# Two z products with their tanh and silu moved from quads 11 to 7, x transposed one quad earlier

### What is the reference?

```python
xn = _layernorm(x, ln_g, ln_b)
xn = xn * (1.0 + scale[:, None, :]) + shift[:, None, :]
xz = jnp.einsum('bsd,ed->bse', xn, in_proj_w)
x_in, z = jnp.split(xz, 2, axis=-1)
...
h = h * dA + (dt_t * u_t)[:, :, None] * B_t[:, None, :]   # a scan over 64 steps, 16 states
y = jnp.einsum('bdn,bn->bd', h, C_t)
...
y = jnp.transpose(ys, (1, 0, 2)) + u * D_param
y = y * jax.nn.silu(z)
return jnp.einsum('bsd,ed->bse', y, out_proj_w)
```

### What was edited?

Two z products of tile i+1 (`Z0`, `Z1`) go behind quad 7 instead of quad 11, their tanh and silu go to units 35 and 36 instead of 51 to 53, the row maxima of the scores of pair 5 go from unit 36 to 37, the transposes of the normalised x go behind quad 11 instead of 12 and their evictions to units 53 and 54, and one request for the table with ln (at unit 2) is dropped. Nothing is computed otherwise.

```diff
--- before.py
+++ after.py
@@ -42,14 +42,14 @@
 
 FINISH_AT, STAGED_AT = 2, 3
 OUT_AT = (11, 15)
-SHIFT_AT = (2, 14, 17, 20, 34, 36, 44, 46)
+SHIFT_AT = (2, 14, 17, 20, 34, 37, 44, 46)
 Y_AT = (30, 31, 58, 59)
 YS_AT, YM_AT, HS_AT = 0, 2, (9, 11)
 X1_AT, X1S_AT, X1M_AT = 16, 16, 17
 X_AT, XM_AT, MASK_AT = 23, 29, 51
 V_AT = (18, 21)
 CONV_AT, SILU_AT = (27, 28, 31, 32), (29, 30, 33, 34)
-ZS_AT = (52, 53, 11, 12)
+ZS_AT = (35, 36, 11, 12)
 CAP_AT, STEP_AT = (38, 39, 47, 48), (40, 41, 49, 50)
 
 EXP_AT = (3, 16, 19, 22, 36, 39, 46, 48)
@@ -58,11 +58,11 @@
 H_AT, TH_AT = (7, 7, 8, 8), (9, 10)
 X1R_AT, X1Z_AT = 17, (18, 18, 19, 19)
 MIX_AT = (22, 22, 23, 23)
-XR_AT, XZ_AT, AFFINE_AT = 24, (29, 30, 33, 36), (55, 56)
+XR_AT, XZ_AT, AFFINE_AT = 24, (29, 30, 33, 36), (53, 54)
 Q_AT, K_AT, C_AT = (58, 59), (61, 61), (1, 1, 5, 9)
 PRE_AT, THU_AT = (26, 27, 30, 31), (28, 29, 32, 34)
 KEEP_AT = (53, 54)
-THZ_AT = (51, 52, 11, 12)
+THZ_AT = (35, 36, 11, 12)
 XD_AT, SP_AT, B_AT = 38, (39, 40, 48, 50), (62, 63, 4, 5)
 
 ADD_AT = (53, 54, 59, 60)
@@ -70,9 +70,9 @@
 
 BEHIND = {
     -1: ("S0", "B2", "C2", "B3", "YN"), 0: ("T0", "C3", "Z2", "Z3"), 1: ("OUT", "S1"), 2: ("O", "S2", "V0"), 3: ("S3", "V1", "T1", "X"),
-    4: ("PV0", "T2", "U0"), 5: ("PV1", "U1", "T3", "PV2"), 6: ("U2", "PV3", "U3", "S4"), 7: ("XD", "S5"),
+    4: ("PV0", "T2", "U0"), 5: ("PV1", "U1", "T3", "PV2"), 6: ("U2", "PV3", "U3", "S4"), 7: ("Z0", "XD", "Z1", "S5"),
     8: ("DT0", "T4", "DT1", "PV4", "T5"), 9: ("S6", "S7", "PV5", "DT2"), 10: ("T6", "DT3", "PV6"),
-    11: ("Z0", "T7", "Z1"), 12: ("XN", "PV7", "Q0", "Q1"), 13: ("K0", "K1", "B0"),
+    11: ("T7", "XN"), 12: ("PV7", "Q0", "Q1"), 13: ("K0", "K1", "B0"),
     14: ("B1", "C0", "C1"),
 }
 
@@ -633,7 +633,6 @@
 
             def middle_step(j, products, in_tr, k):
                 if k == YR_AT:
-                    with_log()
                     inverse_deviation(1, j * 2)
                 for s in range(SUB):
                     if k == YZ_AT[s]:
```

### What does the profiler show before the change?

How to read it: one execution, slowest core, us unless ns; L and a number is a source line. 1 busy time by engine, 2 the same in 40 slices (tenths; PEclk the granted TensorE clock), 3 DMA queues, 4 the chain that set the end, 5 groups by cost and what they waited for, 6 DMA issues and landing times.

```text
span 2948.9 us, 38325 instructions
## 1 busy us (share of the span) xinstructions
PE 2134.8 (72%) x10696; PEld 984.2 (33%) x10696; DVE 2574.2 (87%) x3516; ACT 1590.7 (54%) x2836; POOL 2025.4 (69%) x1380
## 2 busy tenths in 40 slices
PE   2877777777777777786777877677877777766553
PEld 2543233243433324333233423334343333422111
DVE  2258999989898998989989898998989899899997
ACT  1356565655556455555645656565554646546542
POOL 0016685968668596776858678595866859678897
PEclk8798787887878778788878878878787887877675
DMA  4023134323323332323332322332332333233340
GB/s 132 8 73 80 50 78 94 93 65 93 82 54 79 93 93 65 80 63 78 86 93 78 80 59 65 91 93 70 88 86 50 79 93 86 65 86 86 85 92 23
DMA packets 167008, 227.41 MB, mean 77 GB/s; under 512 B 31248, under 2 KB 83376, under 8 KB 166896
## 3 DMA queue, kind: packets, MB, share of 16 engines
q1 hardware_dynamic: 166896, 226.27, 31.6%
HBM read 175.24 MB, written 50.99 MB: 77 GB/s over the span
## 4 chain that ended last, share of the span: by engine, by line
POOL 38%; issue 33%; DVE 14%; PE 9%; ACT 5%; SPq 1%; POOLq 1%; DMA 0%; DVEq 0%; ACTq 0%
POOL bu L438 30%; DVE hp L857 5%; POOL hp L447 5%; DVE hp L866 3%; PE front L1080 2%; ACT stage L516 2%; PE front L986 2%; ACT da L611 1%; POOL xt L427 1%; POOL stage L453 1%; POOL gate L460 1%; DVE stats L762 1%; PE front L1018 1%; DVE pre L826 1%; PE front L1014 1%
## 5 line engine op out<-in xcount | busy, mean ns | idle before, releaser
L438 POOL TENSOR_TENSOR bu<-rep,b_rep 128x512 f32<-128x512 f32 x1024 | 1578.8, 1551 | 701.3 <-DVE hp L857 677.8
L857 DVE TENSOR_TENSOR_SCAN hp<-da,bu 128x512 f32<-128x512 f32 x1024 | 1232.5, 1211 | 114.1 <-ACT da L611 96.2
L611 ACT ACTIVATE da<-rep,a_col 128x504 f32<-128x504 f32 x1024 | 697.5, 685 | 546.3 <-DVE hp L857 544.0
L866 DVE TENSOR_TENSOR hp<-hp,c_rep 128x512 f32<-128x512 f32 x832 | 640.7, 772 | 0.0
L1095 PE MATMUL acc<-hp,sel_red 128*32 128x512 f32 x2048 | 364.7, 793 | 258.9 <-DVE hp L866 258.8
L986 PE MATMUL front<-xm,w_in 128*128 128x512 f32 x512 | 318.4, 761 | 36.3 <-ACT stage L516 27.7
L1014 PE MATMUL front<-mask_bias,sel_b 128*128 128x512 f32 x256 | 191.4, 839 | 129.6 <-DVE pre L826 87.5
L447 POOL TENSOR_TENSOR hp<-hp,c_rep 128x512 f32<-128x512 f32 x192 | 256.0, 1333 | 0.0
L1080 PE MATMUL front<-xd,sel_bc 96*128 96x512 f32 x256 | 171.9, 791 | 102.0 <-DVE prob L793 60.4
L453 POOL TENSOR_TENSOR stage<-stage,u 128x512 f32<-128x512 f32 x64 | 102.4, 1600 | 173.3 <-DVE stage L850 173.3
L1018 PEld LDWEIGHTS front<-kk,qh 32*64 32x64 f32 x2048 | 151.8, 172 | 138.1 <-issue 138.1
(11 more groups left out here) (111 smaller groups left out, 2959.8 us busy)
## 6 DMA issues: line engine op xcount, KB each, us to landing
rep<-staged SPq DMA_DIRECT2D x512, 256.0 KB, 6.3
staged<-stage SPq DMA_DIRECT2D x64, 512.0 KB, 4.2
xt<-in_x SPq DMA_DIRECT2D x16, 512.0 KB, 3.8
gate<-gate_rows SPq DMA_DIRECT2D x32, 256.0 KB, 4.0
xz<-in_x SPq DMA_DIRECT2D x16, 512.0 KB
x_rows<-xt SPq DMA_DIRECT2D x16, 512.0 KB, 4.7
x_keep<-x_rows SPq DMA_DIRECT2D x16, 512.0 KB, 4.5
out_x<-gate SPq DMA_DIRECT2D x16, 512.0 KB, 3.2
```

Of the source, the lines that this page charges most:

```text
L438: nc.gpsimd.tensor_tensor(bu[:, k % BU_RING], rep4[:, c % 2, 1, q], b_rep[:, g], ALU.mult).then_inc(bu_ready, 1)
L611: nc.scalar.activation(seqs(da[k % 2][:])[:, :, 1:T], seqs(rep4[:, c % 2, 0, q])[:, :, 1:T], ACT.Exp, scale=a_col[:, u:u + 1]).then_inc(da ...
L857: v.tensor_tensor_scan(hp[:, k % HP_RING], da[k % 2][:], bu[:, k % BU_RING], 0.0, ALU.mult, ALU.add).then_inc(scanned, 1)
L866: v.tensor_tensor(slot, slot, c_rep[:, k // QD % NG], ALU.mult).then_inc(ch_ready, 1)
```

### How long did it take before?

| what | us |
|---|---|
| median of three runs | 2948.61 |
| profiled execution | 2950.68 |
| its span in the trace | 2948.9 |
| VectorE (DVE) busy | 2574.2 (87%) |
| GpSimd (POOL) busy | 2025.4 (69%) |
| ScalarE (ACT) busy | 1590.7 (54%) |
| TensorE (PE) busy | 2134.8 (72%) |
| VectorE's scan waiting for ScalarE's decay, whole span | 96.2 in 96 waits |
| VectorE's silu of z waiting for ScalarE's tanh, whole span | 2.6 in 2 waits |
| VectorE's row maxima of the scores waiting for TensorE, whole span | 43.8 in 18 waits |

### What happened to the run time?

New time over old: 1.0103, so slower.

| | before | after |
|---|---|---|
| median, us | 2948.23 (2947.08 to 2952.14, 4 runs) | 2978.34 (2974.99 to 2985.53, 4 runs) |
| ratio, 95% interval | 1 | 1.0103 (1.008 to 1.0126) |
| profiled execution, us | 2950.68 | 2975.22 |
| its span, us | 2948.9 | 2973.4 |
| VectorE (DVE) busy, us | 2574.2 | 2571.9 |

A forecast was written before the change was run, and what follows sets the result against it. VectorE was taken to set the pace with its own work unchanged, so only its waits counted. The sum was 2948.6 - 2 (loads saved) + 0.5 (new waits), about 2947 us, range 2937 to 2957.

The forecast's parts named there:

- What the change saves: Two of ScalarE's six table loads per tile go, some 41 us over 16 tiles, nearly all idle time: about -2 us.
- a wait of 0.56 us: VectorE's wait at 1586.14, claimed as the only one near the removed loads, ahead of the load and with another cause.
- The handover of the bank to the scores of pair 5: Units 34 to 37: scores start at about 1555.9, end near 1558.0, are read at about 1559.4; 1.4 us to spare.
- New waits: about 0 to +1 us: Waits added by the tighter handover at units 34 to 37, over the whole kernel; entered in the sum as +0.5.
- The way to slower: Half-clock scores take about 4 us, second z product's tanh delays decay 37: 0.8 us in 14 tiles, 2960 us; slower: 0.18.

### Why was the prediction wrong?

A tile's scan has 64 units; in each, ScalarE makes a decay and VectorE scans with it, and the pieces of other tiles stand at fixed units between. Two of these matter here: the scores of pair 5 (of the attention), which TensorE makes, and the first softplus, which ScalarE computes from step sizes that VectorE has capped.

**What the change saves: borne out.** The forecast was that the two table loads removed from units 2 and 51, 41 us of ScalarE's time over the 16 tiles, lie in its idle time and give about 2 us. ScalarE's busy time fell by 42.3 us and the kernel did not get faster. In a kernel otherwise at the time of before (1.0003 times it), putting both loads back as loads of the table already there gave 1.0016 times it, and the intervals overlap. One reading of the forecast was wrong without harm: it called a wait of 0.56 us the only one near these loads, but its view also has the scan at 1633.48 waiting 1.52 us for a decay, 11.5 us behind the second load. With the loads gone, units 0 to 7 took the same time in 12 of 14 tiles.

**The handover of the bank to the scores of pair 5: right in itself.** They were forecast to start 7.25 us behind the scan of unit 34 and to end about 1.4 us before their reader. In the trace they started 7.25 us behind it, ended at 1573.24 and were read at 1574.40, 1.2 us later, and no wait stands ahead of the reader.

**"New waits: about 0 to +1 us", the term for what the change adds: this term failed.** The forecast followed TensorE's slip to the scores and stopped there, and checked only the two readers named in the change. It did not follow the slip one piece further, to the transposes of the probabilities behind it, and it did not look at the remaining table load, the one ahead of the first softplus. The new term is 1.02 to 1.03 us in each of 14 tiles, about 14 us, read at the gap from scan 39 to scan 40.

The main cause, outright: ScalarE works in a fixed order, and ahead of the load of the table with ln stands a copy that waits for TensorE's transposes. With the z products ahead of it TensorE's chain came 2.0 us later, VectorE's only 1.0 us. Before, the load ended at 1562.16 and VectorE's capped step size was ready at 1562.07, so the load was hidden with nothing to spare. After, the step size was ready at about 1578.2 and the load ended at 1579.36. Softplus, the exp of pair 5 and the decay of unit 40 are done in order behind it, and the scan of unit 40 waits 1.16 us instead of 0.21 us in the mean of 15 tiles. Moving this one load ahead of the copy, so that it runs while ScalarE waits for TensorE, brought the changed kernel from 1.0103 to 1.0003 times the kernel before (2954.28 us, where before had 2954.76 us). TensorE's transposes came as late as in the changed kernel (12.34 us behind scan 34), and its mean granted clock was lower (0.765 for 0.785), so TensorE's slip costs next to nothing when the load does not stand behind it. In the kernel before, with z in its old place, moving the same load between exp and ln of that softplus cost 1.28% (2991.46 us), 1.2 us of it in each of 14 tiles at this scan. So the term of the tiles is shown from both sides.

The Trainium skill, "ScalarE: Activation LUTs", section "What ACT_TABLE_LOAD costs", gives 1283 ns for the load plus a drain of about 1380 ns, 2.66 us in all. The trace agrees with the first number (1.28 us in every row). It does not show the second: the load at 1578.08 starts 0.02 us after the instruction ahead of it ends, and the next one starts at 1579.38, 0.02 us after its end. Here the measurement decides, 1.28 us.

**The size.** The 14 us are read directly. The rest of the loss, about 16 us by the medians and about 10 us in the profiled pair (24.5 us of span in all), is not as firmly tied down. It vanished with the load, and two places show in the profiled executions.

The first is the fill of the pipeline, ahead of the first scan, and there the load costs TensorE its clock. The stretch from the copy of `xd` (inputs of B, C and the step sizes), which stands shortly ahead of the load, to the first decay took 35.7 and 35.6 us in two executions of the changed kernel and 28.6 us with the load moved. (Before the change it took 34.4 us, with the z products in it.) Behind the load stand the first softplus and an exp that TensorE needs. TensorE's row after that wait, a later row, and the granted clock of the 13 us from there (columns of the last row: busy and number of PE, weight loads, DVE, ACT, POOL, then the granted clock, as a share of 2.4 GHz, the DMA share and GB/s), in the changed kernel:

```profile
204.83 0.66 PE L1025 MATMUL tr<-ident,prob 128*128 128x128 f32 x4 [2.35 <-ACT prob L522]
...
208.86 2.08 PE L1013 MATMUL front<-mask_bias,sel_b 128*128 128x512 f32 x2
```

```profile
205.00:218.00 13.00, 13.00 (x64) 7.02 (x63) 4.30 (x7) 3.32 (x7) 3.21 (x3) 0.52 0.84 211
```

and with the load moved:

```profile
209.20 0.66 PE L1024 MATMUL tr<-ident,prob 128*128 128x128 f32 x4 [0.94 <-ACT prob L522]
...
211.67 1.12 PE L1012 MATMUL front<-mask_bias,sel_b 128*128 128x512 f32 x2
```

```profile
209.00:222.00 13.00, 10.60 (x110) 6.78 (x110) 7.43 (x13) 7.92 (x15) 6.56 (x7) 1.00 0.80 205
```

After 2.35 us without work TensorE ran at 1.2 GHz, and the same two matmuls took 2.08 us; after 0.94 us it stayed at 2.4 GHz and they took 1.12 us. The load on the way and the slower clock behind it are together worth 7 us. The start of the first scan hides it (235.2 us in the changed kernel, 234.0 us with the load moved), because all that lies ahead of that copy took 5.8 us longer in the second execution. That difference is not the load's: a second execution of the changed kernel had it too, and reached its first scan at 241.5 us.

The second place is unit 18. The waits for TensorE's sum there came to 41.4 us, for 34.7 us before and 36.4 us with the load moved. TensorE spends a part of these waits at half its clock, in both kernels behind 2.63 us without work. The stretch around one of them in the changed kernel, and the same tile with the load moved:

```profile
972.00:988.00 16.00, 12.91 (x69) 7.64 (x70) 11.66 (x23) 7.45 (x13) 10.03 (x8) 0.68 0.39 110
```

```profile
967.00:983.00 16.00, 12.73 (x78) 7.08 (x80) 13.18 (x26) 7.46 (x13) 10.21 (x8) 0.79 0.38 107
```

The wait was 3.67 us at a granted clock of 0.68 and 2.34 us at 0.79. At 0.68 more of the stretch runs at 1.2 GHz and less at 2.4 GHz. Five tiles of the changed kernel had the long wait, two of the kernel before, one with the load moved. Which tiles have it changes between two executions of the same changed kernel (3, 4, 6, 10 and 12 in one, 3, 9, 10, 11 and 12 in the other). What sets it, and why it was commoner in the changed kernel, stays open.

**The way to slower** named in the forecast was half a clock for the scores and the tanh of the second z product holding up the decay of unit 37, 2960 us. The tanh did not hold up a scan. The kind was right (ScalarE's order ahead of a decay), the place and the size were not: the measured 2978 us lies 18 us above it.

### What carries over to other kernels?

On an engine with a fixed order, ask of every instruction that waits for nothing, a table load above all, what gap hides it and how much room it has; here the room was nil, and 1 us of slip in the engine ahead made it 14 us of waits over 14 tiles. Place such a load ahead of a wait and not behind it. When a product is put into another engine's queue, follow the slip to the end of that queue's next few pieces and to what stands behind their readers, not only to the piece next in the same bank.

### What did the runs show of the hardware that was not expected?

- A product of VectorE with both inputs in SBUF takes 0.66 us or up to 1.77 us, and what decides is how much a product of GpSimd has left when it starts. Started 0.20 us before the next one of GpSimd's, with 0.24 us left of the last, it took 0.79 us; started 0.05 us after one, it took 1.77 us. Of the 832 products with C in the trace of before, 648 took under 0.70 us and 35 took 1.7 to 1.8 us; 38 took 1.2 to 1.4 us, and when these started GpSimd's instruction had 0.7 to 0.8 us left. The Trainium skill, "SBUF — State Buffer", section "Who interferes with whom", says that such an instruction contends with a GpSimd instruction that reads SBUF, and that the order of issue decides who blocks; the pair agrees with it. So a shift of well under 1 us can cost 1 us much later: a load exposed at unit 39 gave 1.2 us more at units 52 to 55 in the 7 tiles where a scan had waited 0.17 to 0.27 us there, and at most 0.1 us in 6 others.
- A table load on ScalarE can cost TensorE its clock. In the fill of the pipeline a load ahead of an exp left TensorE 2.35 us without work, and the granted clock of the next 13 us was 0.52; with the load moved it was 0.94 us and the clock 1.00, and the stretch to the first decay took 7 us less. In the kernel before, TensorE stood 2.06 us without work at this place and the clock stayed at 1.00.
- Tiles are repeated to within a few hundredths of a microsecond over units 28 to 48 for hundreds of microseconds, in all kernels here. So a comparison of the starts of one instruction finds 1 us in 175 us, which the totals of the page (96.2 for 109.4 us) only hint at.
